# Operand jobs and attention in one block: loads, maxima and values reordered at the head of 13 attention stages

**Trace summary.** How to read it: one execution, slowest core, us unless ns; L and a number is a source line. 1 busy time by engine, 2 the same in 40 slices (tenths; PEclk the granted TensorE clock), 3 DMA queues, 4 the chain that set the end, 5 groups by cost and what they waited for, 6 DMA issues and landing times. The chain is left out here.

```text
span 4665.3 us, 87336 instructions
## 1 busy us (share of the span) xinstructions
PE 3651.0 (78%) x33692; PEld 1696.6 (36%) x33692; DVE 3073.2 (66%) x6261; ACT 2513.9 (54%) x3319; POOL 748.4 (16%) x736
## 2 busy tenths in 40 slices
PE   5999999957775886768865887768866788658879
PEld 2555555524532223322323223322233223232236
DVE  4666666653356984589655994569845895569931
ACT  3555555533244783457642774447834576427733
POOL 2434343320112001300013001120013000130000
PEclk9999999978887997979977998879978899769979
DMA  1000000012124211422124221242114221242201
GB/s 53 5 10 5 10 5 1 1 53 83 30 71 110 48 38 60 111 54 45 33 65 120 45 47 34 72 109 45 38 62 113 51 51 27 65 120 48 49 20 32
DMA packets 239654, 237.58 MB, mean 51 GB/s; under 512 B 23854, under 2 KB 210314, under 8 KB 238090
## 3 DMA queue, kind: packets, MB, share of 16 engines
q1 hardware_dynamic: 239242, 231.91, 19.1%
HBM read 137.55 MB, written 93.43 MB: 50 GB/s over the span
## 5 line engine op out<-in xcount | busy, mean ns | idle before, releaser
L1276 ACT ACTIVATE probs<-psum 128x1024 f32<-128x1024 f32 x1472 | 1498.1, 1026 | 423.3 <-PE psum L1210 406.2
L1291 DVE TENSOR_REDUCE mp<-psum 128x1 f32<-128x400 f32 (+1 forms) x3072 | 1602.5, 569 | 128.8 <-PE psum L1180 107.9
L1180 PE MATMUL psum<-kst,qst 57*128 57x400 bf16 (+1 forms) x3072 | 548.2, 353 | 345.7 <-DVE mp L1291 271.0
L1223 PE MATMUL psum<-probs,v_ctx 128*9 128x256 f32 (+1 forms) x9984 | 776.7, 384 | 0.0
L1210 PE MATMUL psum<-qst,kst 57*128 57x256 bf16 (+1 forms) x5888 | 595.4, 282 | 0.0
L799 DVE TENSOR_REDUCE mp<-psum 128x2 f32<-128x928 f32 (+1 forms) x256 | 287.3, 1122 | 304.2 <-PE psum L618 303.6
L312 POOL TENSOR_SCALAR rstd<-mv 128x2 f32<-128x2 f32 x84 | 19.1, 227 | 2784.7 <-DVE mv L338 2784.5
L1210 PEld LDWEIGHTS psum<-qst,kst 57*128 57x128 bf16 (+1 forms) x5888 | 180.0, 97 | 603.8 <-issue 557.5
L1304 DVE TENSOR_REDUCE nm<-psum 128x2 bf16<-128x512 f32 x448 | 289.4, 693 | 125.0 <-PE psum L1187 112.3
L1180 PEld LDWEIGHTS psum<-kst,qst 57*128 57x128 bf16 x3072 | 152.2, 94 | 560.2 <-DVE mp L1291 404.5
L747 ACT ACTIVATE probs<-psum 128x1024 f32<-128x1024 f32 (+1 forms) x256 | 248.3, 970 | 160.6 <-PE psum L644 154.6
(11 more groups left out here) (199 smaller groups left out, 4619.0 us busy)
## 6 DMA issues: line engine op xcount, KB each, us to landing
kst<-k_ctx_parts SPq DMA_DIRECT2D x192, 350.2 KB
qst<-q_parts SPq DMA_DIRECT2D x416, 56.0 KB
k_ctx_parts<-hi_layers SPq DMA_DIRECT2D x72, 300.0 KB, 4.0
k_ctx_parts<-mid_layers SPq DMA_DIRECT2D x72, 200.0 KB, 3.4
kst<-k_self_parts SPq DMA_DIRECT2D x192, 56.0 KB
q_parts<-hi_layers SPq DMA_DIRECT2D x24, 384.0 KB, 2.6
l_moe_w<-in_L_w SPq DMA_DIRECT2D x32, 256.0 KB, 2.7
W<-in_layers SPq DMA_DIRECT2D x7, 1155.0 KB
```

The lines of the kernel that those rows point to most:

```text
L1180: mm = pe.matmul(psum[:, bank(n + hh), 0:cut[c + 1] - cut[c]], qst[rows, r, j, qt * P:(qt + 1) * P], kst[rows, r, j, cut[c]:cut[c + 1]], s ...
L1223: mm = pe.matmul(psum[VW * c:VW * c + VC, AB, 0:S], v[0:n, b, t, 4 * quad + c, :], probs[0:n, m % NP, (2 * hh + j) * S:(2 * hh + j + 1) * ...
L1276: act.activation(probs[0:n, s % NP, :], psum[0:n, slot(("step", s)):slot(("step", s)) + 2, :].rearrange("p a n -> p (a n)"), ACT.Exp, scal ...
L1291: dve.tensor_reduce(mp[:, u % 2, 2 * j + qt, hh, c:c + 1], psum[:, bank(n + hh), 0:cut[c + 1] - cut[c]], op=ALU.max, axis=AX.X).then_inc(m ...
```

**Timings so far.**

- median of three executions: 4662.05 us (4660.34 to 4670.31)
- the profiled execution: 4667.31 us, span 4665.3 us
- mean granted TensorE clock: 0.899 of full
- VectorE, ScalarE, TensorE busy: 3073.2, 2513.9, 3651.0 us
- first operand matmul to last normalised output, first layer's context stage: 379.4 us
- the same of its self stage: 96.9 us

**Task.**

```python
for i in range(NL):
    xn = _adaln(x, noise_emb, n1_w[i], n1_b[i])
    qkv = xn @ qkv_w[i].T
    q, k, v = jnp.split(qkv, 3, axis=-1)
    q = _rope(q.reshape(B, L, H, HD))
    k = _rope(k.reshape(B, L, H, HD))
    v = v.reshape(B, L, H, HD)
    a = _attn(q, k, v, src_mask).reshape(B, L, D) @ so_w[i].T
    x = x + a
    xn = _adaln(x, noise_emb, n2_w[i], n2_b[i])
    q = _rope((xn @ cq_w[i].T).reshape(B, L, H, HD))
    k = _rope((context @ ck_w[i].T).reshape(B, LC, H, HD))
    v = (context @ cv_w[i].T).reshape(B, LC, H, HD)
    a = _attn(q, k, v, ctx_mask).reshape(B, L, D) @ co_w[i].T
    x = x + a
...
```

**Change tried.**

`make_operands` goes; its jobs run in the block of `attention`, which takes them as arguments, with a function `needed(u)` that tells how many jobs have to be written before unit u can be loaded: two or four of four in the first and self stages, 6, 10, 14 or 18 of 18 in a context stage. There is one barrier a stage where there were two.

- SP issues the loads of the first units (three, or two in a context stage) as soon as the DMAs of job `needed` are issued and those before it have landed; here behind job 2 (counted from 0) or job 6.
- Values move out of the jobs: one before each of the pairs of `max_first` that are left, a last one behind them. They use the banks 7, 1 and 3.
- `max_among`: with 18 jobs, the first eight pairs of unit 0 stand behind the jobs 10 to 17, one each, on TensorE and VectorE. With four jobs there are none.
- Operand matmuls use two sets of two banks (0 to 3) and no longer three.
- SP waits for the last landings at the end of the block.

```diff
-    def make_operands(jobs, vjobs, par):
...
-        at = [v * 2 * NJ // (NV - late) for v in range(NV - late)] + [2 * NJ + 4 * v // late for v in range(late)]
...
-        clear()
-    def attention(bufs, NK, k_dram, v, o_tok):
+    def attention(bufs, NK, k_dram, v, o_tok, jobs, vjobs, par, needed):
+        VBANKS = (7, 1, 3)
...
+        AMONG = needed(0) + 4
+        max_among = max_first[0:max(0, NJ - AMONG)]
+        max_first = max_first[len(max_among):]
...
                 def load(u):
...
+                    for i in range(JB):
+                        wait(sp, parts_out[i], 16 * 3 * len(range(i, needed(u), JB)))
...
+                first = list(range(LOADS_AHEAD))
+                for j, job in enumerate(jobs):
+                    n = job["n"]
+                    for part, done in enumerate((hi_done, mid_done, lo_done)):
...
+                        sp.wait_ge(done, j + 1)
+                        sp.dma_start(job["dst"](slice(slots[0], slots[-1] + 1, step)), src).then_inc(parts_out[j % JB], 16)
+                    while first and j >= needed(first[0]):
+                        load(first.pop(0))
+                for u in first:
                     load(u)
...
+                def value(i):
+                    xT, weights, tiles, dst, bias = vjobs[i]
+                    if i == 0:
+                        pe.wait_ge(acc_cleared, 1)
+                    else:
+                        pe.wait_ge(rotated, 2 * NJ)
+                    wait(pe, v_read, i - len(VBANKS) + 1)
...
+                for j, job in enumerate(jobs):
+                    n, to = job["n"], 2 * (j % 2)
+                    wait(pe, rotated, 2 * (j - 1))
+                    pe.matmul(psum[:, to, 0:n], job["w"], job["rhs"], start=True, stop=True).then_inc(straight_made, 1)
+                    if job["ws"] is not None:
+                        pe.matmul(psum[:, to + 1, 0:n], job["ws"], job["rhs"], start=True, stop=True).then_inc(swapped_made, 1)
+                    if j >= AMONG:
+                        max_pair(*max_among[j - AMONG])
+                for i, (u, g) in enumerate(max_first):
                     if g == 0 and u - 1 in turn_first:
                         turn_max(u - 1)
+                    if i < NV:
+                        value(i)
                     max_pair(u, g)
+                for i in range(len(max_first), NV):
+                    value(i)
+                pe.wait_ge(v_read, NV)
...
+                for j in range(NJ):
+                    high(j)
+                    if j >= 1:
+                        middle(j - 1)
+                value(0)
+                middle(NJ - 1)
+                for i, (u, g) in enumerate(max_first):
+                    if g == 0 and u - 1 in turn_first:
+                        rows(u - 1)
+                    if 1 <= i < NV:
+                        value(i)
...
+                for j, job in enumerate(jobs):
+                    n, frm = job["n"], 2 * (j % 2)
+                    dve.wait_ge(straight_made, j + 1)
+                    wait(dve, total_made, j - JB + 1)
...
+                    if j >= 1:
+                        remainder(j - 1)
+                    if j >= AMONG:
+                        max_pair(*max_among[j - AMONG])
+                remainder(NJ - 1)
                 for u, g in max_first:
                     max_pair(u, g)
...
-            make_operands(jobs, vjobs, par)
-            attention(bufs, SC, k_ctx_d, v_ctx, o_tok)
+            attention(bufs, SC, k_ctx_d, v_ctx, o_tok, jobs, vjobs, par, needed=lambda u: NTOK // 512 + 4 * (u // QUADS + 1))
```

More of the change, by code:

```diff
@@ L933, in make_operands @@
         parts = (hi, mid, lo)
-        steps = 2 * (NJ + 2)
-        late = min(NV, 5)
-        at = [v * 2 * NJ // (NV - late) for v in range(NV - late)] + [2 * NJ + 4 * v // late for v in range(late)]
[L938 to L1056, removed]
@@ L1110, in attention @@
         uses, count = {}, 0
-        for u, g in max_first:
+        for u, g in max_among + max_first:
             uses["max", u, g], count = count, count + 2
@@ L1156, in rows @@
                     sp.dma_start(qst[0:65:64, u % RING, :, :].rearrange("p j n -> p (j n)"), srow[0:65:64, u % 2, :]).then_inc(rows_in[u % 2], 16)
-                for u in range(LOADS_AHEAD):
+                first = list(range(LOADS_AHEAD))
+                for j, job in enumerate(jobs):
+                    n = job["n"]
+                    for part, done in enumerate((hi_done, mid_done, lo_done)):
+                        slots = [s for s in range(BIAS) if job["parts"][s] == part]
+                        step = slots[1] - slots[0] if len(slots) > 1 else 1
+                        src = parts[part][:, j % JB, 0:n].unsqueeze(1).to_broadcast([P, len(slots), n])
+                        sp.wait_ge(done, j + 1)
[3 more added lines that the diff above has]
+                for u in first:
                     load(u)
@@ L1163, in _ @@
                         load(u + LOADS_AHEAD)
+                for i in range(JB):
+                    wait(sp, parts_out[i], 16 * 3 * len(range(i, NJ, JB)))
                 for h in range(2):
@@ L1266, in copy_o, with middle, value, high @@
                     act.activation(oT[:, u % 2, :], psum[:, AB, 0:S], ACT.Copy).then_inc(o_copied, 1)
+                def middle(j):
+                    n = jobs[j]["n"]
+                    act.wait_ge(rest_done, j + 1)
+                    act.activation(mid[:, j % JB, 0:n], rest[:, j % JB, 0:n], ACT.Copy).then_inc(mid_done, 1)
+                def value(i):
+                    _, _, tiles, dst, _ = vjobs[i]
+                    act.wait_ge(v_made, i + 1)
+                    act.activation(dst, psum[0:tiles[0][1], VBANKS[i % len(VBANKS)], 0:len(tiles) * D].rearrange("k (t h e) -> k t h e", t=len(tiles), h=H),
+                                   ACT.Copy).then_inc(v_read, 1)
+                def high(j):
+                    n = jobs[j]["n"]
+                    act.wait_ge(total_made, j + 1)
+                    wait(act, parts_out[j % JB], 16 * 3 * (j // JB))
+                    act.activation(hi[:, j % JB, 0:n], tot[:, j % JB, 0:n], ACT.Copy).then_inc(hi_done, 1)
+                for j in range(NJ):
[9 more added lines that the diff above has]
+                        value(i)
+                for i in range(len(max_first), NV):
+                    value(i)
                 for u in turn_first:
-                    rows(u)
+                    if ("max", u + 1, 0) not in [("max", *x) for x in max_first]:
+                        rows(u)
                 for s in range(LAST + 1):
@@ L1329, in _, with last_part @@
                         normalise(turn_o_at[s])
+            @block.gpsimd
+            def _(pool):
+                def last_part(j):
+                    n = jobs[j]["n"]
+                    pool.wait_ge(mid_done, j + 1)
+                    wait(pool, parts_out[j % JB], 16 * 3 * (j // JB))
+                    pool.tensor_tensor(lo[:, j % JB, 0:n], rest[:, j % JB, 0:n], mid[:, j % JB, 0:n], ALU.subtract).then_inc(lo_done, 1)
+                for j, job in enumerate(jobs):
+                    n = job["n"]
+                    pool.wait_ge(rotated, 2 * (j + 1))
+                    wait(pool, rest_done, j - JB + 1)
+                    if job["ws"] is None:
+                        pool.tensor_copy(tot[:, j % JB, 0:n], mixA[:, j % JB, 0:n]).then_inc(total_made, 1)
+                    else:
+                        pool.tensor_tensor(tot[:, j % JB, 0:n], mixA[:, j % JB, 0:n], mixB[:, j % JB, 0:n], ALU.add).then_inc(total_made, 1)
+                    if j >= 2:
+                        last_part(j - 2)
+                for j in range(max(0, NJ - 2), NJ):
+                    last_part(j)
         clear()
@@ L1652, in build_program @@
             vjobs.append((xnT, wqkv[:, 2 * D:3 * D], [(b * S + t * P, P) for t in range(KTS_SELF)], v_self[:, b, :, :, 0:HD], bvr[0:1, :]))
[L1653 to L1654 removed]
+        attention(bufs, S, k_first_d, v_self, o_tok, jobs, vjobs, par, needed=self_jobs)
         norm_turned(z_sb, affine=(vecs[:, 4:5], vecs[:, 5:6]), project=(o_tok, oTT, wo2[:, :], bor[0:1, :]))
@@ L1696, in build_program @@
                 vjobs.append((xnT, w("v"), [(b * S + t * P, P) for t in range(KTS_SELF)], v_self[:, b, :, :, 0:HD], None))
-            make_operands(jobs, vjobs, par)
-            attention(bufs, S, k_self_d, v_self, o_tok)
+            attention(bufs, S, k_self_d, v_self, o_tok, jobs, vjobs, par, needed=self_jobs)
             norm_turned(z_sb, modulate=(w("n2"), w("n2b")), project=(o_tok, oTT, w("so"), None))
```

23 lines of the change are left out of this document (20 added, 3 removed).

**After the run.** The kernel now needs 2.5% less time.

The changed kernel takes 4548.05 us (median of 4 runs, 4537.45 to 4554.13), the kernel before, beside it on the same chip, 4663.47 us (4660.34 to 4670.31): ratio 0.9748, 95% interval 0.9727 to 0.977. The forecast was 4552. The profiled execution has a span of 4545.7 us against 4665.3, at a mean granted clock of 0.925 against 0.899.

What follows compares the result with a forecast made beforehand. VectorE's maxima cost most, and the wait ahead of their first pair sets a context stage's end; a DMA ring paces the operand jobs. 81 (context) + 30 (self) - 1 (first) = 110 us off 4662: 4552 us, range 4525 to 4590.

Steps and rivals of the forecast that it cites:

- A: Context stage, operand jobs: values leave, value(0) no longer stands between job 0's matmuls; all later steps 1.7 us earlier.
- B: Context stage, DMA ring: two loads behind job 6's parts delay job 7's; high(10) 6.7 us late.
- C: Context stage, jobs 10 to 17: a pair each on VectorE and a cold TensorE restart add 2.4 us.
- Rival 2: Context stages: loads hide in the ring's idle DMA time, 8.4 us more gained each; 4502 us, chance 0.12.
- Rival 3: Jobs 10 to 17 fall into single file, kernel slower; 4720 us at 7 us a job, chance 0.05.
- rival 4: Wait moves without shortening: loads at upper price, pairs serial, 3 of 13.5 us left; 4615 us, chance 0.12.
- D: Context stage after high(17): VectorE's last remainder takes 1.2 us; no last landing, barrier or load is waited for.
- E: Context stage, remaining 15 pairs with values: steps of 1.35 us at the upper clock level, 21.8 us in sum.
- Rival 1: Value steps run at the lower clock level, 2.2 us each; context stages gain nothing; 4633 us, chance 0.15.
- F: Context stage, first six score steps: TensorE enters them at its upper clock level; 3 us gained.
- Self stages: Six self stages: first pair 5.85 us earlier, value 2 costs 0.85; 5.0 us less each, 30 together.
- First stage: First, unlayered stage: three values cost about 7 us where 6 are won; 1 us slower.

Runs made afterwards that it cites:

- a3: Changed kernel, but in context stages unit 1's load is issued behind job 17's parts, only unit 0's behind job 6's; ratio 0.9693 to the kernel before.
- a2: As a1, but in context stages both loads are issued behind job 17's parts, not job 6's; ratio 0.9933 to the kernel before.
- a4: Changed kernel with the change in the six context stages only; first and self stages keep the old operand block; ratio 0.9801 to the kernel before.
- a1: Changed kernel without pairs of maxima among the operand jobs, all 23 behind the last job; ratio 0.988 to the kernel before.
- b1: Changed kernel, but context stages' sixteen values stand among jobs 0 to 15 on one bank, none between pairs; ratio 0.9811 to the kernel before.
- b5: As b1, but with no pairs among the jobs, all 23 behind the last one; ratio 0.9916 to the kernel before.
- d2: Changed kernel, but between the pairs of units 0 and 1 the value stands ahead of the turn of unit 0's maxima; ratio 0.972 to the kernel before.
- c0: The changed kernel itself, unaltered, run again on the chip of another set; ratio 0.9749 to the kernel before.
- d1: Changed kernel, but matmuls of the first four score steps of each context stage run twice into the same bank; ratio 0.9736 to the kernel before.
- d3: Changed kernel with the edits of a3, d1, d2, and first and self stages' values all right behind the last job; ratio 0.9649 to the kernel before.

**Why the prediction was right, step by step.**

The time came within 4 us, but in part by luck, as errors of both signs met: context stages 2.5 us each (15 in all) better than forecast, self stages 1.1 each (7) worse, the first 3.3 better. That makes 122 us for 110 in the profiled executions; between the medians it is 115. In the first context stage `high(17)` stands at PE0 + 59.9 us, 63.9 forecast; A to C tell where the 4.0 us went.

- **A** held: 1.7 us forecast; `high(0)` came 5.77 us after PE0 for 7.54 in that stage, 1.8, and 1.5 in the mean of six.
- **B** held, 1.7 us too dear: `high(10)` 10.4 us after `high(9)` for some 11, and 35.3 after `high(0)` for 37.0. That both loads' data makes the jam, a3 shows by taking half of it away (five issues fewer on SP's queue, at 0.45 us, would have left some 8 us). Rival 2, loads hidden in the ring, is out by the same run and by a2. The rule named with B, from the Trainium skill, DMA: Bandwidth & Descriptors, section Queues, rings and completion order, agrees: `high(10)` waited 9.45 us for parts of its ring that were issued behind the loads. The measured table in the Trainium skill, DMA: Bandwidth & Descriptors, section Bandwidth, has 341 GB/s at 1 MB, for loads issued from GpSimd; this ring differs, with 189 to 236 GB/s at 0.82 to 0.99 busy while the loads ran in it.
- **C** is the term that was mis-sized, by 2.2 us here. It gave the pairs among the jobs 2.4 us, of which 1.4 came from 2.8 us of VectorE a job; the job takes it 2.41, under the ring's 2.67. The cycle of jobs 10 to 17 is 2.70 us (2.71 before; means of six stages), 35 of the 42 `high` of jobs 11 to 17 still wait for a DMA of the ring (41 before), the other seven for GpSimd's sum, and beside a4 a1 shows 0.34 us a stage. The cold restart is there (1.70 us), but `high(11)` waits 1.55 us for a DMA behind it, so it costs nothing. Rival 3, single file, and rival 4 are out; VectorE has 1 us left in 17, though.
- **D, E** held in their sum: 22.8 us from `high(17)` to the first score for 23.0, the value steps 1.37 us at the upper level for 1.35. The parts of a step came out otherwise: 1.09 us from a value to its pair (0.89 forecast) and 0.27 from the pair to the next value (0.3); no idle time of a semaphore stands between them in the steps at 1442 to 1444, so the 0.15 put in for one is not seen. Nor is the level kept throughout: three stages hold 1.00 and take 21.3 us, three fall behind the wait at the turn (two of them also start cold) and take 22.8 to 24.0. Rival 1 is out. What the values are worth there is another matter: they do not save time against pairs alone (b1: 18.8 us), out of the jobs they spare the ring the 5.7 us of b5's placing, and they keep TensorE busy.
- **F** failed in what it left out. TensorE "enters the scores at its upper level", but keeps it in one stage of six. In that one the gain is 282.0 - 278.7 = 3.3 us for the 3.2 worked out; the mean is 1.5 for 3.
- **Self stages**, 3.9 us for 5.0: the step that failed is that values 1 and 3 fit under VectorE's reductions. At the lower level a value makes pairs 1.69 us apart for 1.41, 0.6 for the two, and first pair to first score takes 11.40 us for 9.87. The other 0.96 are value 2 after the turn (by d2, 10.44 us), 0.85 forecast. The first pair comes 5.56 us earlier, for 5.85.
- **First stage**: to the first score it is 0.95 us longer, for 1 forecast; that it ends 2.3 us sooner lies in its score phase, whose length scatters by more than that, 60.0 to 63.4 us over all these runs.

By ratios, the 0.0252 of the change part into 0.0132 (62 us) for the eight pairs among the jobs (a1), 0.0053 for the loads inside the ring (a1 to a2), 0.0053 for the first and the self stages (a4), and 0.0014, 6 us, for all else in the context stages. Each has an interval of 0.0015 or more to either side, so the last is not told from nothing; the 0.0132 holds what the score phase lost in a1.

**What to carry to other kernels.**

Work of an engine that waits for a DMA ring is nearly free inside the ring, here eight pairs for 0.34 us a stage; but a bulk load put into the same ring holds it up for most of its own time (7.9 of 11.5 us here), so split it and put there only what the first consumer needs. Look at what the clock does behind a dense stretch, not only in it: gaps in the first score steps undid half of what the warm entrance could give, and matmuls whose result is not needed brought it back in 11 stages of 12. Where a queue is bound to wait (a turn, a load), let independent work of the same engine stand in front of the wait.

**What was not expected of the hardware.**

The ring's pace differs from set to set: the changed kernel's cycle of jobs 10 to 17 was 2.70 us at first and 2.91 in c0, and the kernel before took 4663, 4678, 4690 and 4691 us, while the changed kernel's ratio to it was 0.9748 and 0.9749. That the chip makes the difference is likely, not shown. In five stages of six TensorE fell from 1.00 to 0.50 of its clock 3.1 to 5.3 us after the first score, in steps of about 1.0 us in which it idles 0.35 to 0.46, and came back only behind the first products with the values; with those gaps filled it fell in none of d1's six stages and in one of d3's.
